# Attention units of a two-layer block: a new order of events in each unit, one burst for key blocks 0 and 1, and separate ways for q and k through DRAM

## The chip, the cores and the metric

The kernel runs on one core of a Trainium2 chip. The metric is the device time of one execution, in microseconds (us). TensorE is called PE, VectorE DVE, ScalarE ACT, GpSimd POOL; SP is the engine that only issues DMAs here.

## The reference

The input is 8 batches of 512 tokens with 128 channels. Mixtures of experts and attentions take turns, each on a layer norm of its input and with a residual. Only the attentions matter here:

```python
x = x + 0.5 * moe0(ln(x))
x = x + attn0(ln(x))          # keys and values from a stride-2 depthwise conv: 256 keys, no mask
x = x + 0.5 * moe0(ln(x))
x = x + 0.5 * ffn1(ln(x))     # ln once more, CAUSAL attention with residual, then its own mixture
x = x + attn1(ln(x))          # CAUSAL attention
x = x + 0.5 * ffn1(ln(x))     # as above
# attention, 16 heads of 8 channels:
att = einsum('bhqd,bhkd->bhqk', q, k) / sqrt(8)
out = einsum('bhqk,bhkd->bhqd', softmax(att), v) @ out_w + out_b
```

So one function `attention` is built four times: attn0 (with the conv, here "conv"), attn1f (causal, normed twice), attn1 (causal), and attn1f again.

## The kernel before, in words

**Units.** An attention is 32 units: batch `b` of 8 by head group `g` of 4, four heads each, `u = 4b + g`. Score and value matrices of one unit stay on the chip. For a unit PE computes score chunks (`score_chunk`, L327; 12 chunks in a causal stage, 8 in the conv one) in a ring of three PSUM banks, ACT takes the exponential of each (`pt`, L375), and PE multiplies the result with the values (`values`, L284: tile `vs`), one burst of matmuls per key block. With each score chunk PE also computes one tile of plain scores for the row maxima of unit u+2 (`max_tile`, L230; three more banks), which DVE reduces (L474). So a unit is a row of 12 or 8 pairs of a score chunk and a max tile.

**The loop of the row maxima.** The maxima of unit u+1 are transposed on PE in unit u (event `max_T`, L239), copied negated by ACT (event `nm`, L407), split in three bf16 parts on POOL (`max_split`, L556 to L562), and stored by SP (`put_max`, L634, three DMAs) as three extra rows of the queries `qa`, so that the score matmul subtracts them. Score chunk 0 of unit u+1 waits for these DMAs (semaphore `m_landed`).

**Other events.** `o_out` is ACT's copy of the value result to SBUF (`osb`, L413), `o_T` its transposes on PE (L296), which DVE divides by the sums (L482, L486). In units with g = 3 the next but one batch enters: `x_T` (transposes of the normed input `xa`, L248, copied by ACT to `xnT`), `q` (L254) and `k` (L261). At g = 1 `v` (L266) follows, at g = 0 the output of the batch before (`ctx_T` L303, `out` L310). POOL norms the entering batch in g = 2 (L572).

**One bank for many.** All of `max_T`, `x_T`, `q`, `k`, `v`, `o_T`, `ctx_T`, `out` use one PSUM bank, MISC. `take_misc` makes each user wait until the copy of the user before it is done.

**What sets the order.** The table `when` says after which pair of the unit each event stands; `order(u)` merges them in a list, and PE, ACT and DVE each run through this list in order. POOL and SP have their order written out by hand.

**Queries and keys through DRAM.** `q32` and `k32` are split in three bf16 parts each on POOL (`split`), written to DRAM by SP (`write_parts`, L616: six DMAs for q, six for k) and read back per head group in the layout that the score matmuls need (`load`, L626: two DMAs for `qa`, two for `ka`). The max tile 0 of unit u+2 waits for its group's load (`qk_landed`). SP issues the loads of batch b+1 in the units g = 0 (groups 0 and 1) and g = 1 (groups 2 and 3), each behind `put_max(u+1)`, and the writes of batch b+2 in g = 3.

```python
for i in range(NCH):
    plan.append(("score", i))
    if u + 2 < U:
        plan.append(("max", i))
    plan += [(name, n) for name, n in events if when[name] == i]
```

## Time and profile before

| | |
|---|---|
| median of 3 runs | 2505.59 us (2497.21 to 2508.5) |
| profiled execution | 2503.36 us |
| its span, first to last instruction | 2501.6 us, mean granted clock of TensorE 0.835 |
| PE busy | 1739.9 us (70%) |
| DVE, ACT, POOL busy | 1360.0, 1019.4, 909.6 us |
| attn0, from its first score to its last exponential | 226.2 to 529.5 us |
| attn1f, attn1, attn1f, the same | 737.5 to 1075.3, 1450.0 to 1774.7, 1833.4 to 2171.3 us |

The span is almost the time of the execution (1.8 us less). The shares are means over mixtures and attentions, so they say little about the attentions alone: these are the four stretches in the last two rows, 303, 338, 325 and 338 us of the span.

### The profile page before, as it was taken

How to read it: one execution, taken by the hardware profiler on the slowest of the kernel's cores; microseconds unless marked ns; L12 is line 12 of the kernel's file. 1: busy time of each engine (PE TensorE's matmuls, PEld its weight loads, DVE VectorE, ACT ScalarE, POOL GpSimd, SP SyncE). 2: the span in 40 equal slices, each digit the busy share in tenths (PEclk: the TensorE clock that was granted, in tenths of full speed). 3: DMA queues.
4: the chain of work that ended last, by engine and by line, in shares of the span. 5: the costliest groups of instructions: out<-in, count | busy, mean ns of one | idle time of the engine just before them, and what ended most of it. 6: DMA issues, size and time to landing. Idle time of an engine off the chain costs nothing. (4 is left out here: it accounts for less than half of the span.)

```text
span 2501.6 us, 47327 instructions
## 1 busy us (share of the span) xinstructions
PE 1739.9 (70%) x17550; PEld 1049.7 (42%) x17552; DVE 1360.0 (54%) x2997; ACT 1019.4 (41%) x2086; POOL 909.6 (36%) x1420
## 2 busy tenths in 40 slices
PE   3426777764368998953776389999589899746672
PEld 3322233333335555542555155555245555434451
DVE  5544566644356676757110577777367667583013
ACT  1112555531126666620211056666346666511220
POOL 1223434302334545102665234442153543005662
PEclk9965899966759999965888589999689999857886
DMA  6132222111432222110332432321033232012434
GB/s 195 49 103 77 59 59 69 49 50 31 122 89 66 79 79 62 44 51 13 90 69 60 118 85 72 87 71 54 27 86 93 56 85 72 2 51 54 75 75 122
DMA packets 223567, 178.23 MB, mean 71 GB/s; under 512 B 32968, under 2 KB 211280, under 8 KB 222977
## 3 DMA queue, kind: packets, MB, share of 16 engines
q1 hardware_dynamic: 213120, 157.50, 22.4%
q0 software_dynamic: 10240, 17.96, 3.7%
q8 instruction: 133, 2.18, 0.4%
q14 instruction: 74, 0.60, 0.1%
HBM read 104.47 MB, written 72.35 MB: 71 GB/s over the span
## 5 line engine op out<-in xcount | busy, mean ns | idle before, releaser
L474 DVE TENSOR_REDUCE mx<-PS 128x2 f32<-128x512 f32 (+3 forms) x1408 | 803.4, 614 | 375.2 <-PE PS L215 282.8
L375 ACT ACTIVATE pt<-PS 128x512 f32<-128x512 f32 (+2 forms) x1408 | 715.4, 533 | 447.9 <-PE PS L215 322.5
L327 PE MATMUL PS<-qa,ka 51*128 51x512 bf16 (+3 forms) x1792 | 502.3, 322 | 40.5 <-ACT pt L375 18.0
L230 PE MATMUL PS<-ka,qa 48*128 48x256 bf16 (+3 forms) x2048 | 515.8, 311 | 12.5 <-DMA ka<-k_parts 10.2
L284 PE MATMUL PS<-pt,vs 128*32 128x512 f32 (+3 forms) x3584 | 359.7, 494 | 1.9 <-ACT pt L375 1.7
L215 PE MATMUL PS<-mask_q,identh 64*128 64x128 bf16 (+1 forms) x3072 | 359.2, 209 | 0.0
L215 PE MATMUL PS<-mask_k,identh 64*128 64x64 bf16 (+1 forms) x3072 | 346.2, 204 | 0.0
L985 POOL DMA_INDIRECT pt<-xn_rows,idx x160 | 165.9, 1037 | 431.8 <-DVE idx L919 384.0
L327 PEld LDWEIGHTS PS<-qa,ka 51*128 51x128 bf16 x1792 | 166.0, 94 | 332.7 <-ACT pt L375 195.5
L215 PEld LDWEIGHTS PS<-mask_q,identh 64*128 64x128 bf16 x3072 | 278.2, 98 | 38.9 <-issue 11.0
L215 PEld LDWEIGHTS PS<-mask_k,identh 64*128 64x128 bf16 x3072 | 271.1, 96 | 44.5 <-issue 3.6
L556 POOL CAST nm<-nm 16x128 bf16<-16x128 f32 x128 | 36.2, 283 | 637.7 <-ACT nm L407 593.4
L811 ACT ACTIVATE pt<-PS,f1b 128x512 f32<-128x512 f32 x128 | 84.1, 687 | 383.5 <-PE PS L760 327.7
L994 POOL DMA_INDIRECT y_rows<-pt,idx x160 | 159.7, 998 | 152.9 <-DVE pt L954 110.4
L771 PE MATMUL PS<-pt 128*128 128x128 f32 x1280 | 184.8, 311 | 33.6 <-ACT pt L811 26.4
L771 PEld LDWEIGHTS PS<-pt 128*128 128x128 f32 x1280 | 178.2, 226 | 43.9 <-issue 26.2
L230 PEld LDWEIGHTS PS<-ka,qa 48*128 48x128 bf16 x2048 | 173.8, 95 | 35.9 <-DMA ka<-k_parts 15.6
L760 PE MATMUL PS<-pt 128*128 128x512 f32 (+1 forms) x384 | 156.2, 546 | 5.4 <-issue 2.4
L296 PE MATMUL PS<-ident,osb 128*128 128x128 f32 x512 | 84.4, 288 | 88.9 <-ACT osb L413 84.3
L248 PE MATMUL PS<-ident,xa 128*128 128x128 f32 x128 | 26.1, 338 | 171.2 <-DVE xa L138 149.8
L946 DVE COPY pt<-PS 128x512 f32<-128x512 f32 (+1 forms) x48 | 28.9, 603 | 201.5 <-PE PS L750 72.9
L954 DVE TENSOR_TENSOR pt<-PS,f1b 128x512 f32<-128x512 f32 x32 | 22.1, 692 | 190.3 <-remote 134.3
(188 smaller groups left out, 2206.7 us busy)
## 6 DMA issues: line engine op xcount, KB each, us to landing
pt<-in_f_w SPq DMA_DIRECT2D x96, 256.0 KB
q_parts<-parts SPq DMA_DIRECT2D x192, 128.0 KB, 2.4
qa<-q_parts SPq DMA_DIRECT2D x256, 96.0 KB, 2.3
k_parts<-parts SPq DMA_DIRECT2D x144, 128.0 KB, 2.4
ka<-k_parts SPq DMA_DIRECT2D x192, 96.0 KB, 2.4
pt<-y_rows SPq DMA_DIRECT2D x64, 256.0 KB, 5.3
xn_rows<-xn SPq DMA_DIRECT2D x32, 256.0 KB, 2.3
qa<-nm SPq DMA_DIRECT2D x384, 4.0 KB
```

The lines of the kernel that those rows point to most:

```text
L215: mm = pe.matmul(PS[:, bank, col + lo:col + hi], k.identh[half * HALF:(half + 1) * HALF, j, :], table[half * HALF:(half + 1) * HALF, j, lo ...
L230: mm = pe.matmul(PS[:, bank, i * n:(i + 1) * n], k.qa[rows, b % 2, g, h // 2, qb * P:(qb + 1) * P], k.ka[rows, b % 2, g, h // 2, 0:n], sta ...
L284: mm = pe.matmul(PS[32 * h:32 * h + 32, O_BANK, q0:S], k.vs[:, g, kb, h, :], k.pt[:, u % 2, at[c] + i * n:at[c] + (i + 1) * n], start=(kb ...
L296: mm = pe.transpose(PS[:, MISC, q * P:(q + 1) * P], k.osb[:, q * P:(q + 1) * P], k.ident[:, :])
L327: mm = pe.matmul(PS[:, bank, i * n:(i + 1) * n], k.ka[rows, b % 2, g, h // 2, kb * P:(kb + 1) * P], k.qa[rows, b % 2, g, h // 2, q0:S], st ...
L375: nc.scalar.activation(k.pt[:, u % 2, at[c]:at[c] + len(heads) * n], PS[:, SC_BANK + c % RING, 0:len(heads) * n], ACT.Exp, scale=SCORE_SCA ...
L474: nc.vector.tensor_reduce(out, PS[:, MX_BANK + t % RING, 0:len(heads) * n] .rearrange("p (h n) -> p h n", n=n), AX.X, ALU.max).then_inc(s. ...
L760: pe.matmul(PS[:, H_BANK + f, 0:capacity], k.w1[:, par, f * P:(f + 1) * P], k.xeT[:, par, 0:capacity], start=True, stop=True).then_inc(s.h ...
L771: mm = pe.matmul(PS[:, Y_BANK + par, t * P:(t + 1) * P], k.hT[:, par, f, t * P:(t + 1) * P], k.w2[:, par, f, :], start=(f == 0), stop=(f = ...
L811: nc.scalar.activation(k.hT[:, par, f, 0:capacity], PS[:, H_BANK + f, 0:capacity], GELU, bias=w.b1[:, bass.ds(e * FC + f, 1)]).then_inc(s. ...
L985: pool.indirect_dma_start(k.xe[:, e % 2, t, :], None, k.xn_dram[:, :], bass.IndirectOffsetOnAxis(k.idx[:, 0, n:n + 1], 0), bounds_check=T ...
L994: pool.indirect_dma_start(k.y_rows[:, :], bass.IndirectOffsetOnAxis(k.idx[:, 1, n:n + 1], 0), k.ys[:, e % 2, t, :], None, bounds_check=2 * ...
```

## The change

The two tables `when` are new: in both `x_T` goes behind pair 3, `o_out` ahead of `nm`, and `q`, `k`, `ctx_T`, `out` elsewhere. In the causal one, the values of key blocks 0 and 1 are one burst after pair 9 (before: one after pair 6, one after pair 9), and `o_T` stays after pair 5 alone. `max_T` and `nm` stand ahead of `ctx_T` and `out` in the list of events. The q and k parts get semaphores of their own and two DRAM buffers each; the split and the write of k of batch b+1 move from unit g = 3 of b-1 to unit g = 0 of b, its loads from g = 0 and 1 to g = 1 and 2. At the start of a stage DVE splits the first k, and SP stores the first maxima ahead of the loads of groups 2 and 3 and of the writes of batch 1.

```diff
-        when = {"x_T": 0, "value_p": 1, "max_T": 1, "nm": 2, "q": 3, "o_out": 3, "o_T": 5, "value0": 6, "k": 7,
-                "ctx_T": 7, "v": 7, "value1": 9, "out": 9}
-        early, late = ((0,), (1,)), (2, 3)
+        when = {"value_p": 1, "max_T": 1, "o_out": 2, "nm": 3, "x_T": 3, "o_T": 5, "q": 6, "ctx_T": 6, "k": 8, "v": 7,
+                "out": 8, "value0": 9}
+        early, late = ((0, 1),), (2, 3)
...
-        when = {"x_T": 0, "value_p": 1, "max_T": 1, "nm": 2, "q": 2, "o_out": 3, "o_T": 4, "value0": 5, "k": 5,
-                "ctx_T": 5, "v": 5, "out": 7}
+        when = {"value_p": 1, "max_T": 1, "o_out": 2, "nm": 3, "x_T": 3, "o_T": 5, "value0": 5, "q": 6, "ctx_T": 6,
+                "k": 7, "v": 6, "out": 7}
...
+        if u + 1 < U:
+            events += [("max_T", u + 1), ("nm", u + 1)]
         if u and g == 0:
             events += [("ctx_T", b - 1), ("out", b - 1)]
-        if u + 1 < U:
-            events += [("max_T", u + 1), ("nm", u + 1)]
...
+            def split_first_keys():
+
+                full, n = k.k32[:, 0:nk], nk
+                dve.wait_ge(*s.k_free.at(1))
+                hi, mid, lo = (k.parts[:, 1, j, 0:n] for j in range(3))
+                nc.vector.tensor_copy(hi, full).then_inc(s.sk_step.h, 1)
+                dve.wait_ge(*s.sk_step.at(1))
+                nc.vector.tensor_tensor(k.restk[:, 0:n], full, hi, ALU.subtract).then_inc(s.sk_step.h, 1)
+                dve.wait_ge(*s.sk_step.at(2))
+                nc.vector.tensor_copy(mid, k.restk[:, 0:n]).then_inc(s.sk_step.h, 1)
+                dve.wait_ge(*s.sk_step.at(3))
+                nc.vector.tensor_tensor(lo, k.restk[:, 0:n], mid, ALU.subtract).then_inc(s.kp_ready.h, 1)
...
-            for b in range(2):
-                norm(b)
-                if conv and b == 0:
-                    convolve(b)
-                if b == 0:
-                    value_rows(b)
+            norm(0)
+            if conv:
+                convolve(0)
+            norm(1)
+            split_first_keys()
+            value_rows(0)
...
-                if side == 0 and b >= 1:
-                    pool.wait_ge(*s.parts_written.at(16 * 2 * NPROD * b))
+                if b >= 1:
+                    pool.wait_ge(*(s.q_written if side == 0 else s.k_written).at(16 * WRITES * b))
...
             split(0, 0)
-            split(1, 0)
             for g in range(G):
                 spread(0, g)
             split(0, 1)
+            max_split(0)
             split(1, 1)
-            add_bias(0)
-            max_split(0)
-            add_bias(1)
             for u in range(U):
                 b, g = u // G, u % G
                 if u + 1 < U:
                     max_split(u + 1)
                 if g == 0 and b >= 1:
+                    if b + 1 < B:
+                        split(1, b + 1)
                     spread(b, 3)
+                if u < 2:
+                    add_bias(u)
                 if g >= 1 and b + 1 < B:
                     spread(b + 1, g - 1)
                 if g == 2 and b + 2 < B:
...
                     add_bias(b + 2)
                 if g == 3 and b + 2 < B:
                     split(0, b + 2)
-                    split(1, b + 2)
...
-            def write_parts(b):
-                if b >= 1:
+            def write_parts(b, side):
+                parts, n, scratch = ((Q_PARTS, S, k.q_dram), (K_PARTS, nk, k.k_dram))[side]
+                ready, written = ((s.qp_ready, s.q_written), (s.kp_ready, s.k_written))[side]
+                if b >= 2:
                     for g in range(G):
-                        sp.wait_ge(*s.qk_landed[g].at(64 * b))
-                for side, parts, n, scratch in ((0, Q_PARTS, S, k.q_dram), (1, K_PARTS, nk, k.k_dram)):
-                    sp.wait_ge(*s.pq_ready.at(2 * b + side + 1))
-                    for r, part in enumerate(parts):
-                        sp.dma_start(scratch[r, :, :, 0:n].rearrange("d h t -> h d t"),
-                                     k.parts[:, side, part, 0:n]).then_inc(s.parts_written.h, 16)
+                        sp.wait_ge(*s.qk_landed[g].at(64 * (b - 1)))
+                sp.wait_ge(*ready.at(b + 1))
+                for r, part in enumerate(parts):
+                    sp.dma_start(scratch[b % 2, r, :, :, 0:n].rearrange("d h t -> h d t"),
+                                 k.parts[:, side, part, 0:n]).then_inc(written.h, 16)
 
             def load(b, g):
-                sp.wait_ge(*s.parts_written.at(16 * 2 * NPROD * (b + 1)))
                 if b >= 2:
                     sp.wait_ge(*s.sc_full.at((4 * (b - 2) + g + 1) * NCH))
-                for arr, scratch, n in ((k.qa, k.q_dram, S), (k.ka, k.k_dram, nk)):
+                for arr, scratch, written, n in ((k.qa, k.q_dram, s.q_written, S), (k.ka, k.k_dram, s.k_written, nk)):
+                    sp.wait_ge(*written.at(16 * WRITES * (b + 1)))
                     for half in range(2):
-                        heads = scratch[:, :, g * HG:(g + 1) * HG, 0:n].rearrange("r d (s f) t -> (r d) f s t", f=2)
+                        heads = scratch[b % 2, :, :, g * HG:(g + 1) * HG, 0:n].rearrange("r d (s f) t -> (r d) f s t", f=2)
...
-            write_parts(0)
-            for g in range(G):
-                load(0, g)
-            write_parts(1)
+            for side in range(2):
+                write_parts(0, side)
+            load(0, 0)
+            load(0, 1)
             put_max(0)
+            load(0, 2)
+            load(0, 3)
+            write_parts(1, 0)
             for u in range(U):
                 b, g = u // G, u % G
                 if u + 1 < U:
                     put_max(u + 1)
-                if g < 2 and b + 1 < B:
-                    load(b + 1, 2 * g)
-                    load(b + 1, 2 * g + 1)
+                if b + 1 < B:
+                    if g == 0:
+                        write_parts(b + 1, 1)
+                    if g in (1, 2):
+                        load(b + 1, 2 * g - 2)
+                        load(b + 1, 2 * g - 1)
                 if g == 3 and b + 2 < B:
-                    write_parts(b + 2)
+                    write_parts(b + 2, 0)
...
-        k.q_dram = nc.dram_tensor("q_parts", (NPROD, D, H, S), BF16).ap()
-        k.k_dram = nc.dram_tensor("k_parts", (NPROD, D, H, S), BF16).ap()
+        k.q_dram = nc.dram_tensor("q_parts", (2, NPROD, D, H, S), BF16).ap()
+        k.k_dram = nc.dram_tensor("k_parts", (2, NPROD, D, H, S), BF16).ap()
```

**ACT in a plain unit of attn0 (g = 2), before and of the change.** `pt` is the exponential of a chunk, `nm` the copy of the maxima, `osb` that of the value result.

```order
L375 ACTIVATE pt<-PS 128x512 [waits pv_done,sc_full]
L375 ACTIVATE pt<-PS 128x512 [waits sc_full] x2
L407 ACTIVATE nm<-PS 16x128 [waits nm_ready,mT_full]
L375 ACTIVATE pt<-PS 128x512 [waits sc_full]
L413 ACTIVATE osb<-PS 128x512 [waits oT_full,pv_done]
L375 ACTIVATE pt<-PS 128x512 [waits sc_full] x4
```

```order
L376 ACTIVATE pt<-PS 128x512 [waits pv_done,sc_full]
L376 ACTIVATE pt<-PS 128x512 [waits sc_full] x2
L414 ACTIVATE osb<-PS 128x512 [waits oT_full,pv_done]
L376 ACTIVATE pt<-PS 128x512 [waits sc_full]
L408 ACTIVATE nm<-PS 16x128 [waits nm_ready,mT_full]
L376 ACTIVATE pt<-PS 128x512 [waits sc_full] x4
```

The copy of the maxima now stands behind one more exponential and the copy of the value result.

**PE in a unit of attn0 with g = 3, around the entry of a batch, before and of the change.** L327/L328 is a score chunk, L230/L231 a max tile, L248/L249 are the transposes `x_T`, L296/L297 those of `o_T`.

```order
L327 MATMUL PS<-qa,ka 128x512 [waits pt_ready,m_landed3]
L230 MATMUL PS<-ka,qa 128x256 [waits max_taken,qk_landed1]
L230 MATMUL PS<-ka,qa 128x256
L248 MATMUL PS<-ident,xa 128x128 [waits oT_free,xa_ready]
L248 MATMUL PS<-ident,xa 128x128 x3
L327 MATMUL PS<-qa,ka 128x512 [waits pt_ready]
```

```order
L328 MATMUL PS<-qa,ka 128x512 [waits pt_ready]
L231 MATMUL PS<-ka,qa 128x256 [waits max_taken]
L231 MATMUL PS<-ka,qa 128x256
L249 MATMUL PS<-ident,xa 128x128 [waits mT_free,xa_ready]
L249 MATMUL PS<-ident,xa 128x128 x3
L328 MATMUL PS<-qa,ka 128x512 [waits pt_ready]
L231 MATMUL PS<-ka,qa 128x256 [waits max_taken]
L231 MATMUL PS<-ka,qa 128x256
L328 MATMUL PS<-qa,ka 128x512 [waits pt_ready]
L231 MATMUL PS<-ka,qa 128x256 [waits max_taken]
L231 MATMUL PS<-ka,qa 128x256
L297 MATMUL PS<-ident,osb 128x128 [waits xT_free,o_free]
```

`x_T` waited for the reading of the last `o_T` (`oT_free`), and stood behind the unit's first pair; now it stands behind the fourth and waits for `nm` (`mT_free`), and `o_T` waits for the copy of `x_T`.

**SP in attn0, from the writes of a later batch to the first loads, before and of the change.** L616/L633 are writes, L626/L643 loads, L634/L651 the maxima.

```order
L616 DMA k_parts<-parts 16x8x256 [waits pq_ready]
L616 DMA k_parts<-parts 16x8x256 x5
L634 DMA qa<-nm 2x8x128 [waits nm_ready]
L634 DMA qa<-nm 2x8x128 x2
L626 DMA qa<-q_parts 48x2x512 [waits sc_full,parts_written]
L626 DMA qa<-q_parts 48x2x512
L626 DMA ka<-k_parts 48x2x256 x2
```

```order
L651 DMA qa<-nm 2x8x128 [waits nm_ready]
L651 DMA qa<-nm 2x8x128 x2
L633 DMA k_parts<-parts 16x8x256 [waits qk_landed3,qk_landed2,kp_ready,qk_landed1,qk_landed0]
L633 DMA k_parts<-parts 16x8x256 x5
L651 DMA qa<-nm 2x8x128 [waits nm_ready]
L651 DMA qa<-nm 2x8x128 x2
L643 DMA qa<-q_parts 48x2x512 [waits q_written,sc_full]
L643 DMA qa<-q_parts 48x2x512
L643 DMA ka<-k_parts 48x2x256 [waits k_written]
L643 DMA ka<-k_parts 48x2x256
```

The write of k now lies between the maxima of two units, and the loads behind the second of them, one unit later than before.

## Rows read from the trace of the kernel before

**Rows 1.** Window of attn0: start:end, us, busy us (instructions) by engine, PE clock, DMA share, GB/s.

```profile
183.00:535.00 352.00, 253.60 (x1624) 99.10 (x1624) 202.84 (x378) 179.34 (x353) 125.12 (x256) 0.82 0.20 56
```

**Rows 2.** Windows of attn0: batch 0, batches 1 to 5, batches 6 and 7.

```profile
226.20:264.70 38.50, 29.81 (x182) 10.87 (x178) 23.52 (x42) 21.02 (x43) 16.27 (x32) 0.78 0.16 43
264.70:462.00 197.30, 150.68 (x1022) 60.26 (x1021) 124.09 (x226) 111.50 (x220) 82.13 (x165) 0.89 0.23 62
462.00:529.50 67.50, 50.20 (x353) 19.26 (x352) 36.48 (x68) 40.84 (x81) 10.75 (x33) 0.87 0.12 32
```

**Rows 3.** Windows of attn0: g = 3, the next g = 0, and four units' sum.

```profile
372.20:383.30 11.10, 7.83 (x55) 3.02 (x54) 6.81 (x13) 6.74 (x13) 8.06 (x15) 1.00 0.04 11
383.30:392.50 9.20, 7.22 (x62) 3.64 (x60) 6.29 (x12) 5.64 (x11) 2.21 (x6) 1.00 0.45 121
sum 36.10, PE 26.36 PEld 11.28 DVE 25.02 ACT 22.27 POOL 16.42; mean PE 6.59 PEld 2.82 DVE 6.26 ACT 5.57 POOL 4.11
```

**Rows 4.** Timeline of a plain unit of attn0: start, us, engine, instruction, [idle before <-releaser].

```profile
487.96 0.39 PE L327 MATMUL PS<-qa,ka 51*128 51x512 bf16 x1 [0.91 <-ACT pt L375]
...
490.71 0.25 ACT L407 ACTIVATE nm<-PS 16x128 f32<-16x128 f32 x1
...
490.87 0.57 ACT L375 ACTIVATE pt<-PS 128x512 f32<-128x512 f32 x1
...
491.34 0.57 ACT L413 ACTIVATE osb<-PS 128x512 f32<-128x512 f32 x1
...
491.82 0.57 ACT L375 ACTIVATE pt<-PS 128x512 f32<-128x512 f32 x1
...
492.67 1.57 SPq L634 DMA_DIRECT2D qa<-nm  x3
...
495.38 0.39 PE L327 MATMUL PS<-qa,ka 51*128 51x512 bf16 x1 [0.90 <-ACT pt L375]
```

**Rows 5.** Timeline of SP in attn0 with g = 1, and the loads' landing.

```profile
476.75 1.59 SPq L634 DMA_DIRECT2D qa<-nm  x3
...
478.44 0.82 SPq L626 DMA_DIRECT2D qa<-q_parts  x2
...
479.30 0.90 SPq L626 DMA_DIRECT2D ka<-k_parts  x2
...
DMA to landing us min/median/max: 1.9/2.2/2.3
```

**Rows 6.** Windows of single units: attn1 g = 1, attn1 g = 3, attn1f g = 3 twice.

```profile
1584.10:1594.20 10.10, 9.44 (x143) 5.85 (x141) 7.72 (x16) 6.39 (x14) 1.69 (x5) 1.00 0.38 109
1603.20:1615.10 11.90, 11.04 (x143) 5.83 (x145) 7.31 (x15) 8.23 (x18) 7.41 (x12) 1.00 0.12 30
897.10:910.70 13.60, 11.10 (x143) 5.94 (x145) 7.22 (x15) 8.37 (x17) 10.21 (x16) 1.00 0.10 25
940.60:955.80 15.20, 12.62 (x144) 6.28 (x146) 7.36 (x15) 8.47 (x19) 10.35 (x16) 0.89 0.07 19
```

**Rows 7.** Timeline of a plain unit of attn1 (g = 2).

```profile
1593.72 0.38 PE L327 MATMUL PS<-qa,ka 51*128 51x512 bf16 x1
...
1597.68 0.66 PE L296 MATMUL PS<-ident,osb 128*128 128x128 f32 x4 [0.53 <-ACT osb L413]
...
1598.39 1.58 SPq L634 DMA_DIRECT2D qa<-nm  x3
...
1598.63 1.07 PE L284 MATMUL PS<-pt,vs 128*32 128x512 f32 x8
...
1601.11 0.85 PE L284 MATMUL PS<-pt,vs 128*32 128x384 f32 x8
...
1602.70 0.38 PE L327 MATMUL PS<-qa,ka 51*128 51x512 bf16 x1
```

**Rows 8.** Timeline of attn1f with g = 3: the transposes of the entering batch.

```profile
898.74 0.66 PE L248 MATMUL PS<-ident,xa 128*128 128x128 f32 x4 [1.71 <-POOL xa L572]
```

**Rows 9.** Timeline of the start of attn1f: the first score chunk.

```profile
736.69 0.60 PE L327 MATMUL PS<-qa,ka 51*128 51x512 bf16 x1 [2.11 <-DMA qa<-nm]
```

More of the change, by code:

```diff
@@ L54 @@
 KSC = MROW + 3
+WRITES = NPROD
 SC_BANK = 0
@@ L395, in copy @@
                     if n >= 1:
-                        act.wait_ge(*s.pq_ready.at(2 * n - 1))
+                        act.wait_ge(*s.qp_ready.at(n))
                     nc.scalar.activation(k.q32, PS[:, MISC, :], ACT.Identity, bias=w.qb).then_inc(s.q_free.h, 1)
@@ L400, in copy @@
                     if n >= 1:
-                        act.wait_ge(*s.pq_ready.at(2 * n))
+                        act.wait_ge(*s.kp_ready.at(n))
                     nc.scalar.activation(k.k32[:, 0:nk], PS[:, MISC, 0:nk], ACT.Identity, bias=w.kb).then_inc(s.k_free.h, 1)
@@ L527, in split @@
                 pool.wait_ge(*(s.q_free if side == 0 else s.k_free).at(b + 1))
-                if side == 0 and b >= 1:
-                    pool.wait_ge(*s.parts_written.at(16 * 2 * NPROD * b))
+                if b >= 1:
+                    pool.wait_ge(*(s.q_written if side == 0 else s.k_written).at(16 * WRITES * b))
+                n_before = 2 * b + side - (b >= 1)
                 hi, mid, lo = (k.parts[:, side, j, 0:n] for j in range(3))
                 pool.tensor_copy(hi, full).then_inc(s.sp_hi.h, 1)
-                pool.wait_ge(*s.sp_hi.at(2 * b + side + 1))
+                pool.wait_ge(*s.sp_hi.at(n_before + 1))
                 pool.tensor_tensor(k.rest[:, 0:n], full, hi, ALU.subtract).then_inc(s.sp_rest.h, 1)
-                pool.wait_ge(*s.sp_rest.at(2 * b + side + 1))
+                pool.wait_ge(*s.sp_rest.at(n_before + 1))
                 pool.tensor_copy(mid, k.rest[:, 0:n]).then_inc(s.sp_mid.h, 1)
-                pool.wait_ge(*s.sp_mid.at(2 * b + side + 1))
-                pool.tensor_tensor(lo, k.rest[:, 0:n], mid, ALU.subtract).then_inc(s.pq_ready.h, 1)
-                pool.wait_ge(*s.pq_ready.at(2 * b + side + 1))
+                pool.wait_ge(*s.sp_mid.at(n_before + 1))
+                done = s.qp_ready if side == 0 else s.kp_ready
+                pool.tensor_tensor(lo, k.rest[:, 0:n], mid, ALU.subtract).then_inc(done.h, 1)
+                pool.wait_ge(*done.at(b + 1))
             def spread(b, g):
@@ L658, in attention @@
         s.oT_full: U, s.oT_free: U, s.rec_done: U, s.vs_ready: U, s.sc_full: U * NCH, s.pt_ready: U * NCH,
-        s.sp_hi: 2 * B, s.sp_rest: 2 * B, s.sp_mid: 2 * B, s.pq_ready: 2 * B, s.parts_written: 16 * 2 * NPROD * B,
+        s.sp_hi: 2 * B - 1, s.sp_rest: 2 * B - 1, s.sp_mid: 2 * B - 1, s.qp_ready: B, s.kp_ready: B, s.sk_step: 3,
+        s.q_written: 16 * WRITES * B, s.k_written: 16 * WRITES * B,
     }
@@ L1077, in __init__ @@
         self.sp_hi, self.sp_rest, self.sp_mid = new("sp_hi"), new("sp_rest"), new("sp_mid")
-        self.pq_ready = new("pq_ready")
-        self.parts_written = new("parts_written")
+        self.sk_step = new("sk_step")
+        self.qp_ready, self.kp_ready = new("qp_ready"), new("kp_ready")
+        self.q_written, self.k_written = new("q_written"), new("k_written")
         self.mT_full, self.mT_free = new("mT_full"), new("mT_free")
@@ L1160, in program @@
         k.q32, k.k32 = sb("q32", [S])[:, :], sb("k32", [S])
-        k.rest = sb("rest", [S])
+        k.rest, k.restk = sb("rest", [S]), sb("restk", [S])
         k.parts = sb("parts", [2, 3, S], BF16)
```

## The prediction

> **What bounds the kernel now.** I read the windows of the stages first. attn0 has PE busy for 253.6 of 352 us [rows 1]: there the engines wait for each other, and a longer chain of waits shows in the time. Its batches 1 to 5 take 197.3 us, 39.5 each, at a granted clock of 0.89 [rows 2]; four units in a row at full clock take 36.1 us [rows 3]. So falls of the clock to its lower level cost about 3.4 us a batch before.
>
> The timeline of a plain attn0 unit shows what paces it [rows 4]. Score chunk 0 starts at 487.96, the copy of the maxima (`nm`) at 490.71, the first DMA of `put_max` at 492.67, the next unit's chunk 0 at 495.38. The unit takes 7.42 us: 2.75 to `nm`, 1.96 for copy, split and issue, 2.71 from the issue to the chunk. The row puts the last wait, 0.90 us, down to an exponential; but chunk 0 also needs the third of those DMAs, which is issued 1.05 us after the first, and I take the loop of the maxima as what ends last. That is a choice: if the exponential were the limit, moving `nm` would cost nothing.
>
> A plain causal unit takes 8.98 us (1593.72 to 1602.70) [rows 7], its g = 1 unit has PE busy 9.44 of 10.10, its g = 3 unit 11.04 of 11.90 [rows 6]. Here PE itself is the bound, and the loop has slack: `put_max` starts 4.67 after chunk 0, and 2.71 later makes 7.4, 1.6 before the next unit.
>
> **The change in attn0.** *The maxima.* The order of ACT shows `nm` behind one more exponential and the copy `osb`. Their pitches are 0.47 (490.87 to 491.34) and 0.48 (491.34 to 491.82) [rows 4], so `nm` is 0.95 later, `put_max` at 5.66 and the next chunk 0 at 8.37. Nothing else in that loop moves. A plain unit goes from 7.42 to about 8.4; bounds 0 (exponentials pace) and +0.95.
>
> *The loads.* The order of SP shows them one unit later, behind the `put_max` of g = 1. From the first DMA of that `put_max` to the last load of a group: issues from 478.44 to 480.20 against 476.75, the group's last at about 479.75, and 2.2 us to land [rows 5], so 5.2 us. With `put_max` at 5.66 the group has landed 10.9 us after chunk 0 of g = 1. Max tile 0 of g = 2 needs it and stands right behind chunk 0, at 8.4: PE stands still for 2.5 us. What is queued there is the whole unit, as PE runs its list in order: chunk 1, the maxima, the next `nm`. Before, the loads had a unit more, and this wait was hidden.
>
> *The entry.* `x_T` now waits for `nm`, `o_T` for the copy of `x_T`, and `q` for the reading of `o_T`. On the other side k's split and write leave g = 3: before, SP wrote q and k one after the other into the next unit, and held up that unit's `put_max`, so g = 0 took 9.2 us [rows 3]. I leave g = 3 at 11.1 as before [rows 3] (bounds 10.5, if the later `x_T` hides behind the longer loop, and 11.7, a plain unit of 8.4 with the old surplus of 3.3), and take 8.9 for g = 0, between 8.4 (loop alone) and 9.4 (q's write still in the way).
>
> Per batch: 8.9 + 10.9 + 8.4 + 11.1 = 39.3, against 36.1 at full clock: +3.2. I let the falls of the clock cost what they cost before. Batches 1 to 5: 5 x 3.2 = +16. Batches 6 and 7 took 67.5 us [rows 2]; batch 6 has the load's wait and a longer loop but no entry (+2.8), batch 7 the loop alone (+1.7): +4.5. Batch 0 gets the wait too, and the quicker start below: 0. attn0: **+20.5**.
>
> **The change in a causal stage.** *One burst.* Eight matmuls over 512 columns take 1.07, over 384 columns 0.85 [rows 7]: 0.22 for 128 columns, so 0.88 and 0.66 for the columns, and 0.2 for each burst. One burst saves 0.2 (bounds 0.1 and 0.3) in 25 of 32 units that I count outside the entry: -5.0.
>
> *The entry.* In the plain unit `o_T` starts 3.96 after chunk 0, after 0.53 idle, released by `osb` [rows 7]. The same three copies (`nm`, exponential, `osb`) end there whichever comes first; so `nm` ends at 3.9 now, `o_T` starts as before, and in g = 3 `x_T` waits until then. PE has done six pairs at 3.43; at about 0.42 a pair (a chunk alone is 0.38) it comes to `x_T` after four at 2.6, and idles 1.35. `o_T` then waits about 0.1 for the copy of `x_T`, and `q` 0.5 for DVE's reading of `o_T`. Busy 11.04 less 0.2, plus 1.95 of waits and 0.1 of gaps: 12.9, against 11.9 in attn1 [rows 6]: six entries, +6.0 (bounds +1 and +12). In attn1f `x_T` waits now for POOL's norm, 1.71 us, and starts at 898.74, 1.64 after the unit's begin [rows 6, 8]; at 3.9 that norm is long done. So from 13.6 to 12.9 four times, and twice from 15.2, where the clock fell to 0.89 [rows 6], to 12.9: -7.4 (bounds 0 and -11).
>
> *The loads.* `put_max` at 4.67 + 0.95 = 5.6, landed 5.2 to 5.6 later, as the keys are twice as many; 11.0 against a g = 1 unit of 10.1 less 0.1: +1.0, seven batches, +7.0 (bounds +0.8 and +1.4 each).
>
> *The rest.* `ctx_T` stands one pair behind `o_T`, before two: a pair less cover, 0.4 in seven units, +2.8. The start: chunk 0 waits 2.11 us for the first maxima [rows 9], which were stored behind the write of batch 1's parts; they go ahead of it now: -2.1. DVE's split of the first k lies in the time in which SP writes q, and is costed at nothing; without that cover its four passes over 512 columns, at 0.48 each like an exponential of that width [rows 4], would be some 2 us a stage.
>
> attn1: -5.0 + 6.0 + 7.0 + 2.8 - 2.1 = **+8.7**. attn1f, each: -5.0 - 7.4 + 7.0 + 2.8 - 2.1 = **-4.7**. The three causal stages together: -0.7.
>
> **Sum.** 20.5 - 0.7 = +19.8. The profiled execution took 2503.4 us, so 2523.2; it lies 2.2 under the median of the runs, well inside the 0.5% (12.5 us) that a measurement of this kernel can tell from no change.
>
> **Two rules beside the rows.** For the load of a group the rows show 5.2 us from the issue ahead of it to its landing, 2.2 of them after its own issue [rows 5]. The Trainium skill, "DMA: Bandwidth & Descriptors", section "Rules for kernel authors", says to issue a DMA early and to wait for it late, since the fixed cost then overlaps with compute. This change does the opposite with the loads. The section "Anatomy of one DMA — SWDGE (gpsimd) path" fits one DMA of GpSimd's path by about 2.0 us and the bytes over 436 GB/s. With the third `put_max` DMA 1.05 us after the first that is an estimate of 3.05 instead of the row's 2.71, a loop of 8.7, and 0.34 x 24 units = 8 us more, 2531; these DMAs are SP's, and the row decides.
>
> **The rivals.**
> *The loads land in time.* The other side, faster. Everything that I add in g = 1 hangs on SP reaching the loads 2.5 us too late in attn0 and 1.0 too late in a causal stage. If it comes to them that much sooner, 7 x 2.5 + 21 x 1.0 = 38.5 us are gone: 2485. For it: the separate semaphores let the `qa` loads go before k is written, and in the causal stage 1.0 of 11 us decides. Against: SP still stands in `put_max` first, and the issues behind it are counted from rows of the same instructions.
>
> *The clock holds in attn0, or the loop doesn't pace it.* At full clock the 3.4 us a batch are saved, over six batches 20.4: 2503. If the exponentials pace, g = 0, g = 2 and g = 3 lose 0.95 less, 2.85 x 7 = 20: the same 2503. For it: the wait in rows 4 is put down to an exponential. Against: a longer wait of PE hardly keeps the clock up.
>
> *The clock falls at `x_T` in the causal stages.* An attn1f entry with a wait of 1.7 us ahead of `x_T` [rows 8] came with a clock of 1.00 four times and of 0.89 twice, and the fall cost 1.6 us [rows 6]. With 1.35 us of idle and then 0.5 in each of 18 entries, at 1.5 us each, the time grows by 27: 2550. Four of six such waits passed without a fall, and this speaks against it. The Trainium skill, "TensorE: Matmul & The Clock Gate", section "A second HAM failure mode: psum-queue depth-cycling", tells of short idles between groups of matmuls between which the clock swings from one level to the other. By that the time would be this rival's 2550; the trace agrees in part, with those two units of six.
>
> **How the numbers follow.** The sum as it stands has 0.57, the loads in time 0.13, the held clock or the wrong pace 0.15, the falling clock 0.15. The forecast is **2523 us**. Its own range, from the bounds of the entry, of the burst and of g = 0 and g = 3, is 2508 to 2540. The range 2500 to 2552 takes in the second and the third rival, and leaves out the first and the ends. Faster by over 0.5% (below 2493) is the first rival, 0.13, and a little of the low tail: 0.15. Within 0.5% (to 2518) are the second rival and the lower part of the main case, 0.29. Slower: the rest, 0.56.
>
> **What would show it.** In the profile after: plain attn0 units of about 8.4 us, `nm` behind `osb`; max tile 0 of g = 2 with a wait for the load of `ka`, 2.5 us in attn0 and 1.0 in the causal stages, in seven batches of each; `x_T` released by `nm` after some 1.4 us; causal g = 3 units of 12.9 in attn1 and attn1f alike; one value burst per unit after pair 9, plain causal units of 8.8; the first chunk's wait gone. The prediction is wrong if attn0 isn't some 20 us longer, or if attn1 isn't longer and attn1f shorter; above all if the max tiles don't wait for loads, or if the granted clock of the stages moves by more than 0.03.

## The result, and the profile after

The changed kernel took 2570.8 us in the median of 8 runs (2564.33 to 2580.38), the one before 2503.68 in 8 runs beside it: a ratio of 1.0271 (95% interval 1.0249 to 1.0292). That is 67 us slower, where 20 were forecast, and outside the range. The profiled execution took 2582.26 us, its span is 2580.5.

Windows from the first exponential of each attention to its last, first of the kernel before, then of the changed one (columns as in [rows 1]):

```profile
226.20:529.50 303.30, 230.69 (x1553) 90.39 (x1549) 184.10 (x334) 173.35 (x343) 109.15 (x230) 0.87 0.19 53
737.50:1075.30 337.80, 304.79 (x4330) 176.91 (x4325) 224.48 (x436) 219.43 (x471) 137.76 (x254) 0.98 0.23 64
1450.00:1774.70 324.70, 302.00 (x4332) 176.17 (x4326) 224.54 (x436) 218.28 (x471) 119.10 (x230) 0.99 0.24 66
1833.40:2171.30 337.90, 304.86 (x4329) 177.17 (x4325) 224.52 (x436) 219.43 (x471) 137.75 (x254) 0.98 0.23 64
```

```profile
219.10:558.40 339.30, 243.98 (x1554) 92.11 (x1554) 184.70 (x334) 170.59 (x343) 112.09 (x232) 0.82 0.19 52
761.90:1104.70 342.80, 299.69 (x4332) 180.88 (x4332) 222.82 (x436) 216.60 (x471) 139.94 (x256) 0.99 0.25 68
1473.10:1827.00 353.90, 310.42 (x4332) 186.00 (x4332) 223.25 (x436) 216.28 (x471) 121.72 (x232) 0.95 0.24 66
1883.10:2249.70 366.60, 325.74 (x4332) 191.07 (x4332) 223.61 (x436) 217.86 (x471) 139.96 (x256) 0.91 0.23 64
```

The stages grew by 36, 5, 29 and 29 us, 99 in all; the gaps ahead of them shrank by about 20. PE ran the same matmuls, yet was busy 1179.8 us instead of 1142.3: 37 us net are slower matmuls, all in the stages whose granted clock fell (0.87 to 0.82, 0.99 to 0.95, 0.98 to 0.91); in the first attn1f, at 0.99, PE was busy 5 us less. The other 62 are idle time. attn1f shows both faces of one code: 343 us at 0.99 the first time, 367 at 0.91 the second.

The timeline of a plain unit of attn0 answers [rows 4]:

```profile
512.86 0.39 PE L328 MATMUL PS<-qa,ka 51*128 51x512 bf16 x1 [0.56 <-DMA qa<-nm]
...
515.93 0.59 ACT L414 ACTIVATE osb<-PS 128x512 f32<-128x512 f32 x1
...
516.40 0.60 ACT L376 ACTIVATE pt<-PS 128x512 f32<-128x512 f32 x1
516.88 0.25 ACT L408 ACTIVATE nm<-PS 16x128 f32<-16x128 f32 x1
...
518.85 1.59 SPq L651 DMA_DIRECT2D qa<-nm  x3
...
521.58 0.39 PE L328 MATMUL PS<-qa,ka 51*128 51x512 bf16 x1 [2.14 <-DMA qa<-nm]
```

`osb` stands first, `nm` starts 4.02 after chunk 0 instead of 2.75 (0.95 is the order, 0.3 the later exponential ahead of it), and the next chunk waits 2.14 us, now put down to the stored maxima themselves. From the first of those DMAs to the chunk it is 2.73, as before (2.71). My estimate of 3.05 from the Trainium skill ("DMA: Bandwidth & Descriptors", section "Anatomy of one DMA — SWDGE (gpsimd) path"), whose fit is for GpSimd's DMAs, does not hold for these of SP.

Max tile 0 behind the late loads, and what score chunks and max tiles waited for in attn0 (us in all, times), of the change and then of the kernel before:

```profile
415.77 0.40 PE L231 MATMUL PS<-ka,qa 48*128 48x256 bf16 x4 [2.30 <-DMA ka<-k_parts]
```

```profile
  DMA qa<-nm: 37.7, 25
  DMA ka<-k_parts: 19.5, 8
```

```profile
  ACT pt L375: 14.9, 23
  DMA qa<-nm: 1.1, 2
```

Before, no max tile waited for a load, and almost no chunk for the maxima.

In attn1f, `x_T` waits for `nm` (against POOL in [rows 8]), and the g = 3 unit answers [rows 6] in two ways:

```profile
796.34 0.63 PE L249 MATMUL PS<-ident,xa 128*128 128x128 f32 x4 [1.57 <-ACT nm L408]
```

```profile
792.50:805.70 13.20, 10.88 (x146) 5.96 (x143) 7.32 (x16) 8.36 (x18) 9.46 (x14) 1.00 0.19 55
1912.10:1929.80 17.70, 15.59 (x146) 7.39 (x143) 7.50 (x16) 8.63 (x18) 9.48 (x14) 0.71 0.27 74
```

The same unit of the same code, with a wait of 1.57 and of 1.56 us, takes 13.2 at full clock and 17.7 where the clock fell. The fall costs 4.5 us, three times the wait.

### The profile page after: what moved, and what is told of

Same layout as the page of the kernel before. It is cut to its first block and busy times, and to the rows that moved or that the text cites. A ratio compares the mean times of both kernels' runs of the same rounds, so it can differ in the third digit from the quotient of the medians.

```text
span 2580.5 us, 47391 instructions
## 1 busy us (share of the span) xinstructions
PE 1776.1 (69%) x17550; PEld 1077.9 (42%) x17552; DVE 1362.7 (53%) x3013; ACT 1011.4 (39%) x2086; POOL 896.6 (35%) x1404
## 5 line engine op out<-in xcount | busy, mean ns | idle before, releaser
L231 PE MATMUL PS<-ka,qa 48*128 48x256 bf16 (+3 forms) x2048 | 520.6, 318 | 57.2 <-DMA ka<-k_parts 54.9
L328 PE MATMUL PS<-qa,ka 51*128 51x512 bf16 (+3 forms) x1792 | 516.3, 332 | 52.8 <-DMA qa<-nm 37.7
L216 PE MATMUL PS<-mask_q,identh 64*128 64x128 bf16 (+1 forms) x3072 | 364.7, 211 | 0.0
L216 PE MATMUL PS<-mask_k,identh 64*128 64x64 bf16 (+1 forms) x3072 | 355.0, 207 | 0.0
L285 PE MATMUL PS<-pt,vs 128*32 128x512 f32 (+3 forms) x3584 | 349.3, 503 | 1.3 <-ACT pt L376 1.2
L216 PEld LDWEIGHTS PS<-mask_k,identh 64*128 64x128 bf16 x3072 | 277.7, 98 | 45.6 <-issue 7.5
L328 PEld LDWEIGHTS PS<-qa,ka 51*128 51x128 bf16 x1792 | 169.7, 96 | 273.7 <-issue 136.3
L231 PEld LDWEIGHTS PS<-ka,qa 48*128 48x128 bf16 x2048 | 174.2, 97 | 85.9 <-DMA ka<-k_parts 66.7
L249 PE MATMUL PS<-ident,xa 128*128 128x128 f32 x128 | 24.8, 326 | 180.5 <-DVE xa L139 135.8
L285 PEld LDWEIGHTS PS<-pt,vs 128*32 128x32 f32 x3584 | 92.9, 113 | 117.5 <-issue 68.9
L297 PE MATMUL PS<-ident,osb 128*128 128x128 f32 x512 | 87.6, 297 | 68.4 <-ACT nm L408 60.0
```

What stands on the lines that cost most here:

```text
L216: mm = pe.matmul(PS[:, bank, col + lo:col + hi], k.identh[half * HALF:(half + 1) * HALF, j, :], table[half * HALF:(half + 1) * HALF, j, lo ...
L231: mm = pe.matmul(PS[:, bank, i * n:(i + 1) * n], k.qa[rows, b % 2, g, h // 2, qb * P:(qb + 1) * P], k.ka[rows, b % 2, g, h // 2, 0:n], sta ...
L285: mm = pe.matmul(PS[32 * h:32 * h + 32, O_BANK, q0:S], k.vs[:, g, kb, h, :], k.pt[:, u % 2, at[c] + i * n:at[c] + (i + 1) * n], start=(kb ...
L297: mm = pe.transpose(PS[:, MISC, q * P:(q + 1) * P], k.osb[:, q * P:(q + 1) * P], k.ident[:, :])
L328: mm = pe.matmul(PS[:, bank, i * n:(i + 1) * n], k.ka[rows, b % 2, g, h // 2, kb * P:(kb + 1) * P], k.qa[rows, b % 2, g, h // 2, q0:S], st ...
```

## The experiments

Ratios are to the kernel before in the same runs, with 95% intervals. Two theories first: **A**, the late loads cost most; **B**, the tables do.

**Loads early again.**

```diff
-                    if b + 1 < B:
-                        split(1, b + 1)
...
+                    split(1, b + 2)
...
-                    if g == 0:
-                        write_parts(b + 1, 1)
-                    if g in (1, 2):
-                        load(b + 1, 2 * g - 2)
-                        load(b + 1, 2 * g - 1)
+                    if u == 0:
+                        write_parts(1, 1)
+                    if g in (0, 1):
+                        load(b + 1, 2 * g)
+                        load(b + 1, 2 * g + 1)
...
                     write_parts(b + 2, 0)
+                    write_parts(b + 2, 1)
```

> The changed kernel with k's split and write back in g = 3 and the loads back in g = 0 and 1 (all else as changed: tables, start, DRAM buffers). Theory A (the late loads cost most of the 67 us, by PE standing still and by the clock that falls after it): the waits of max tile 0 for a load are gone, 7 x 2.5 + 21 x 1.0 = 38 us, and the clock falls behind them, some 20 us more: about 2513. Theory B (the tables cost most: nm and x_T later): only the 38 us at most come back, the falls of the clock at x_T, at g = 3 and in the last batch stay: 2535 to 2555.

2559.0 us, 1.0247 (1.0203 to 1.0291): B, a little above its range. The waits for loads are gone, save in the first batches. But in attn0 both writes now lie ahead of `put_max`, and the next chunk waits for it; SP's issues, then PE:

```profile
353.68 3.79 SPq L632 DMA_DIRECT2D q_parts<-parts  x6
357.65 3.73 SPq L632 DMA_DIRECT2D k_parts<-parts  x6
361.42 1.68 SPq L650 DMA_DIRECT2D qa<-nm  x3
```

```profile
364.23 0.61 PE L328 MATMUL PS<-qa,ka 51*128 51x512 bf16 x1 [5.17 <-DMA qa<-nm]
```

So the late k write spares g = 0 about 4 us (13.9 against 9.8), and the late load costs g = 2 about as much. In the causal stages 12 of the 18 entries ran at a lower clock here, 4 in the change; so the loads' price cannot be read from this run alone.

**The tables of before, in the changed kernel.**

```diff
-        when = {"value_p": 1, "max_T": 1, "o_out": 2, "nm": 3, "x_T": 3, "o_T": 5, "q": 6, "ctx_T": 6, "k": 8, "v": 7,
-                "out": 8, "value0": 9}
-        early, late = ((0, 1),), (2, 3)
+        when = {"x_T": 0, "value_p": 1, "max_T": 1, "nm": 2, "q": 3, "o_out": 3, "o_T": 5, "value0": 6, "k": 7,
+                "ctx_T": 7, "v": 7, "value1": 9, "out": 9}
+        early, late = ((0,), (1,)), (2, 3)
...
-        when = {"value_p": 1, "max_T": 1, "o_out": 2, "nm": 3, "x_T": 3, "o_T": 5, "value0": 5, "q": 6, "ctx_T": 6,
-                "k": 7, "v": 6, "out": 7}
+        when = {"x_T": 0, "value_p": 1, "max_T": 1, "nm": 2, "q": 2, "o_out": 3, "o_T": 4, "value0": 5, "k": 5,
+                "ctx_T": 5, "v": 5, "out": 7}
```

In the list of events `ctx_T` and `out` stand ahead of `max_T` again, as before.

> The changed kernel with both tables, the order of the events and the two bursts of before; the late loads and the new start stay. Theory A: in attn0 put_max at 4.7 and 5.2 for the load make 9.9 against a g = 1 unit of 8.1, so 1.8 us of waiting in seven batches and clock falls stay; in the causal stages 4.7 + 5.4 = 10.1 just fits: 2515 to 2530. Theory B: what the tables cost is gone and the start's gain of about 20 us stays: 2485 to 2500.

2501.6 us, 1.0003 (0.9977 to 1.003). B, though a little above its range: what the late loads cost and the start gains about cancel.

**The new tables alone, in the kernel before** (the edit above the other way).

> The kernel before with the two new tables, the new order of events and the one burst alone; loads, writes and start as before. Theory A: the loop in attn0 costs up to 0.95 in some 24 units and the entries of attn1 6 us, 2510 to 2530. Theory B: the falls of the clock come with the tables, 2503 + 67 + 20 (no quicker start) - 38 (no late loads) = 2550 or more, with units of over 16 us at x_T in the causal stages.

2570.9 us, 1.0284 (1.025 to 1.0318): the whole loss. Theory A falls.

**The new start alone, in the kernel before.** Loads and writes as in the first experiment, tables as in the second.

> The kernel before with the new start, the separate semaphores and the two DRAM buffers alone: tables, bursts and the places of loads and writes as before. Both theories: the starts of the four stages are some 2 to 7 us shorter each, as in the profile of the change, 20 us in all, and nothing else moves: 2484. If it stays at 2503, the gain at the starts is paid back in the first units.

2492.5 us, 0.9969 (0.9939 to 0.9998). By the ratio that is 8 of the 20 us expected. In the profile, an execution of 2484.9 us, the gaps are some 23 us shorter and the first units of the stages 8 longer (attn1f's first takes 11.2 us instead of 8.2); what takes the rest in the median is not shown.

Which event of the tables? **C**, `x_T`'s place; **D**, `nm` behind `osb`. Four runs, three of them edits of the changed kernel:

**x_T first** (the causal line; the conv table has the same edit, here and below).

```diff
-        when = {"value_p": 1, "max_T": 1, "o_out": 2, "nm": 3, "x_T": 3, "o_T": 5, "q": 6, "ctx_T": 6, "k": 8, "v": 7,
+        when = {"value_p": 1, "max_T": 1, "o_out": 2, "nm": 3, "x_T": 0, "o_T": 5, "q": 6, "ctx_T": 6, "k": 8, "v": 7,
```

> The changed kernel with x_T behind pair 0 again in both tables; nm stays behind osb, all else as changed. Theory C (x_T's wait for nm, and the falls of the clock behind it, cost most): causal g = 3 units go from about 13 (17 with a fall) to about 12, in 18 entries 18 x 1.2 = 22 us, and some 16 us of falls, and attn0 gains a few: about 2525. Theory D (the later nm costs most, by the loop in attn0 and the later put_max ahead of the late loads): those waits are untouched, only the 22 us at most come back: 2550 or more.

2593.7 us, 1.0348 (1.0299 to 1.0397): worse, against C. It is no clean test in attn1f, where POOL's norm is late again for the transposes, 14.2 us over 5 waits, or 2.8 each (1.7 before):

```profile
  POOL xa L588: 14.2, 5
```

In attn1 and attn0, where `x_T` found its data, entries got shorter by 0.7 us and by about 1. That `x_T`'s place is not the cause is shown by the swap alone, below, where it stands at its old place.

**nm first.**

```diff
-        when = {"value_p": 1, "max_T": 1, "o_out": 2, "nm": 3, "x_T": 3, "o_T": 5, "q": 6, "ctx_T": 6, "k": 8, "v": 7,
+        when = {"value_p": 1, "max_T": 1, "o_out": 3, "nm": 2, "x_T": 3, "o_T": 5, "q": 6, "ctx_T": 6, "k": 8, "v": 7,
```

> The changed kernel with nm behind pair 2 and o_out behind pair 3 again in both tables; x_T stays behind pair 3, all else as changed. Theory D: attn0's plain units go from 8.5 back to 7.5 or 7.8, the waits of max tile 0 for loads in the causal stages (1.07) go to about 0.1, the falls of the clock behind them go too: 2515 to 2530. Theory C: x_T then waits for nm only until 2.95 instead of 3.9, which takes most of its wait of 1.5 us as well; under C the g = 3 units get shorter by about 1 us and lose their falls, but attn0's plain units and the load waits give nothing: 2530 to 2550. The two differ in where the time comes back.

2484.7 us, 0.9917 (0.989 to 0.9944): 86 us less than the change, by two numbers in each table, and 0.8% faster than before. D, and more than it expected. The waits in attn0 and the four stages:

```profile
  DMA qa<-nm: 21.0, 20
  DMA ka<-k_parts: 20.4, 8
```

```profile
219.00:529.80 310.80, 228.01 (x1554) 88.84 (x1554) 183.15 (x334) 169.62 (x343) 112.38 (x232) 0.88 0.21 57
730.80:1064.70 333.90, 300.48 (x4332) 181.24 (x4332) 222.94 (x436) 215.86 (x471) 139.99 (x256) 0.98 0.25 70
1435.30:1767.90 332.60, 300.33 (x4332) 180.96 (x4332) 223.06 (x436) 214.74 (x471) 121.66 (x232) 0.98 0.25 70
1823.80:2157.10 333.30, 301.27 (x4332) 181.12 (x4332) 223.03 (x436) 215.70 (x471) 139.99 (x256) 0.98 0.25 70
```

The loads are waited for as long as in the change (20.4 against 19.5 us); the maxima 17 us less, and the clock is back at 0.88 and 0.98 in every stage. `x_T` waits 0.61 per entry, and all 12 entries of attn1f take 12.2, at full clock.

**The conv table of before.**

The edit is the second part of that of "the tables of before".

> The changed kernel with the conv table of before; the causal table, the order of events, late loads and start as changed. attn0 was 36 us longer in the profile of the change and 11 longer with all tables of before, so by the sum of the parts 25 us come back: 2546. If the stages were tied by the clock (a slow attn0 carrying over), more; if the causal table costs it all, nothing.

2551.6 us, 1.0187 (1.0136 to 1.0238), near the 2546 of the sum of the parts.

**The new start and one burst, in the kernel before** (`"value0": 9`, `early, late = ((0, 1),), (2, 3)`).

> The kernel before with the new start (separate semaphores, two DRAM buffers) and one value burst at pair 9 in the causal table; every other event, the loads and the writes at their old places. By the plain causal unit of the change (8.78 against 8.97) the burst gives 0.2 us in 32 units of three stages: 19 us less than the new start alone, which had 2492 (0.997 of before): 2473, 0.989. If the burst gives back its gain elsewhere (a longer wait of the next unit, or falls of the clock), no more than the start alone.

2493.6 us, 0.9957 (0.9928 to 0.9985): plain causal units take 8.72, as expected, but attn1f's entries fell in clock nine times of twelve in the profile (15.2 to 16.0 for 13.8), where four did before, and the gain of the burst doesn't show in the time.

**Put together.** The new start, the loads early, the conv table and the order of events of before, and this causal table:

```diff
+        when = {"x_T": 0, "value_p": 1, "max_T": 1, "nm": 2, "q": 3, "o_out": 3, "o_T": 5, "k": 7,
+                "ctx_T": 7, "v": 7, "value0": 9, "out": 9}
+        if twice:
+            when.update({"x_T": 3, "q": 6, "k": 8})
         early, late = ((0, 1),), (2, 3)
```

> Put together from what the runs so far show: new start, loads and k's writes at their old places, the conv table of before; in the causal table nm ahead of osb, one burst, and x_T behind pair 3 (q 6, k 8) in attn1f alone. By the stages' lengths in the profiles (attn0 302, attn1f 326 twice, attn1 320, against 303, 338, 325, 338 before) and 20 us at the starts: 2503 - 30 - 20 = 2455, 0.98. If the start pays its gain back in the first units, as it did alone (0.997), 2465 to 2475.

2458.8 us, 0.9837 (0.9797 to 0.9877), as expected.

**osb directly ahead of nm.**

```diff
-        when = {"value_p": 1, "max_T": 1, "o_out": 2, "nm": 3, "x_T": 3, "o_T": 5, "q": 6, "ctx_T": 6, "k": 8, "v": 7,
+        when = {"value_p": 1, "max_T": 1, "o_out": 2, "nm": 2, "x_T": 3, "o_T": 5, "q": 6, "ctx_T": 6, "k": 8, "v": 7,
```

> The changed kernel with nm behind pair 2, where osb now stands directly ahead of it: nm is late by osb alone, 0.48 us instead of 0.95, all else as changed. Theory D (the later nm costs nearly all of the change's loss): plain attn0 units of 8.0, x_T's wait in the causal stages 1.1 (between 0.61 and 1.57), and a time between the 2485 of nm first and the 2571 of the change: 2505 to 2545. A rival (the order of osb and nm counts, not the time: the unit in which osb stands first is slow whatever the delay): 2560 or more.

2496.9 us, 0.9965 (0.9938 to 0.9992): below the range that D gave, and far below the rival's. Half the delay costs 12 of the 86 us, but that is net of a gain that I had not counted: `osb` is done so early that `o_T` (L297) follows without a wait (0.53 before, [rows 7]). Plain causal units take 8.44 against 8.72 in "nm first"; in 26 units of three stages that is 22 us, so by estimate the half delay itself costs some 34. ACT, then PE, in attn1:

```profile
1595.17 0.59 ACT L414 ACTIVATE osb<-PS 128x512 f32<-128x512 f32 x1
1595.64 0.25 ACT L408 ACTIVATE nm<-PS 16x128 f32<-16x128 f32 x1
```

```profile
1596.04 0.63 PE L297 MATMUL PS<-ident,osb 128*128 128x128 f32 x4
```

**nm first, loads early.** The edits of the first experiment and of "nm first".

> nm behind pair 2 and o_out behind pair 3, x_T behind pair 3, and the loads and k's writes at their old places; the rest as changed. With the late loads this had 2485, and max tile 0 waited some 2 us in attn0, with falls of the clock that made that unit 12.1 to 13.3 instead of 7.6. If the late loads cost what those units show, 7 x 4.7 = 33 us come back, less what the write of k costs in g = 0 (13.9 instead of 9.8 with the early loads and nm late, 4.1 x 6 = 25): 2475 to 2480. In the causal stages some 6 us. If the writes hold put_max up as long as before, no gain.

2470.5 us, 0.9876 (0.9839 to 0.9913): 14 us less than with late loads by the medians, 10 by the ratios, whose intervals just overlap. That is about their price once `nm` is in time. In the profiles all of it lies in the causal stages; in attn0 (310.4 us against 310.8) the early write of k takes back what the loads give. It agrees with the Trainium skill ("DMA: Bandwidth & Descriptors", section "Rules for kernel authors"), that a DMA is issued early and waited for late.

**nm first, x_T first.**

> nm behind pair 2, o_out behind pair 3, and x_T behind pair 0 in both tables; late loads and the rest as changed. In attn1f x_T then waits again for POOL's norm (1.7 us before): 13.7 and more for 12.2 in 12 units, 18 to 30 us with falls; in attn1 and attn0 x_T without a wait: 0 to 6 us less. About 2505. If x_T's place costs nothing when nm is first, 2485.

2515.2 us, 1.0063 (1.0032 to 1.0095): `x_T` behind pair 3 is worth some 30 us when `nm` is in time, by attn1f's entries (14.2 to 17.4 against 12.2).

**The swap alone, in the kernel before.**

```diff
-        when = {"x_T": 0, "value_p": 1, "max_T": 1, "nm": 2, "q": 3, "o_out": 3, "o_T": 5, "value0": 6, "k": 7,
+        when = {"x_T": 0, "value_p": 1, "max_T": 1, "nm": 3, "q": 3, "o_out": 2, "o_T": 5, "value0": 6, "k": 7,
...
-        when = {"x_T": 0, "value_p": 1, "max_T": 1, "nm": 2, "q": 2, "o_out": 3, "o_T": 4, "value0": 5, "k": 5,
+        when = {"x_T": 0, "value_p": 1, "max_T": 1, "nm": 3, "q": 3, "o_out": 2, "o_T": 4, "value0": 5, "k": 5,
```

> The kernel before with nm behind pair 3 and o_out behind pair 2 in both tables, and nothing else but q behind pair 3 in the conv table (behind pair 2 it would wait for a later nm forever). Theory D in its strong form (the swap suffices by itself): attn0's loop 0.95 longer in some 24 units, q waits for nm in 18 causal entries, and the falls of the clock that go with such waits: 2540 to 2570. In its weak form (it costs only because x_T at pair 3 and the late loads hang on nm): the loop and the entries alone, 2510 to 2530.

2572.5 us, 1.0287 (1.0245 to 1.0328): the swap suffices. Windows of the four stages, attn0's waits (1.1 before), and those of `x_T` in the first attn1f (10.3 in 6 before):

```profile
226.40:560.50 334.10, 254.25 (x1553) 95.84 (x1549) 185.33 (x334) 173.48 (x343) 108.75 (x230) 0.79 0.17 48
766.10:1119.50 353.40, 308.69 (x4331) 178.29 (x4326) 224.54 (x436) 219.26 (x471) 137.44 (x254) 0.96 0.22 61
1494.30:1827.60 333.30, 303.76 (x4330) 177.34 (x4325) 224.66 (x436) 218.09 (x471) 118.87 (x230) 0.98 0.23 65
1885.30:2238.10 352.80, 308.60 (x4331) 178.17 (x4326) 224.49 (x436) 219.35 (x471) 137.43 (x254) 0.96 0.22 61
```

```profile
  DMA qa<-nm: 19.6, 11
```

```profile
  POOL xa L572: 15.5, 6
```

Without a late load, attn0 loses 31 us and the causal stages 16, 9 and 15; `q` has taken `x_T`'s part there, and waits 1.3 to 1.7 us for `nm` in each entry. In attn1f POOL's norm, behind the later split of the maxima, comes later for `x_T` too, 2.6 us a wait for 1.7. The clock goes with it: of the 18 causal entries (six in each causal stage) 4 ran at a lower clock before, 10 here and 15 with the tables alone, but none in "nm first" or with `osb` directly ahead of `nm`.

**nm first in the conv table alone.**

```diff
-        when = {"value_p": 1, "max_T": 1, "o_out": 2, "nm": 3, "x_T": 3, "o_T": 5, "value0": 5, "q": 6, "ctx_T": 6,
+        when = {"value_p": 1, "max_T": 1, "o_out": 3, "nm": 2, "x_T": 3, "o_T": 5, "value0": 5, "q": 6, "ctx_T": 6,
```

> The changed kernel with nm behind pair 2 and o_out behind pair 3 in the conv table alone; the causal table as changed. With nm first in both tables the profile had attn0 28 us shorter than the change, and the three causal stages 9, 21 and 33. If the shares add up: 2571 - 28 = 2543, and the rest, some 58 us, is the causal stages'. If the falls of the clock in the causal stages are a matter of the run and not of nm: below 2520.

2560.9 us, 1.023 (1.0184 to 1.0275). Neither forecast: attn0 is 25 us shorter in the profile, the whole only 10 in the median. The three causal stages, the same code, took 1084 us there, 1063 in the profile of the change, 1054 in that with the old conv table: how often the clock falls in them differs from run to run by more than the share that I wanted to read. The division between the stages stays open to some 15 us.

**The fastest, with osb directly ahead of nm** in the causal table of "put together":

```diff
-        when = {"x_T": 0, "value_p": 1, "max_T": 1, "nm": 2, "q": 3, "o_out": 3, "o_T": 5, "k": 7,
+        when = {"x_T": 0, "value_p": 1, "max_T": 1, "nm": 2, "q": 3, "o_out": 2, "o_T": 5, "k": 7,
```

> The fastest so far (0.984) with osb directly ahead of nm, both behind pair 2, in the causal table. In the run with nm half way plain causal units took 8.44 instead of 8.72, since o_T found its data earlier; in about 25 units of three stages that is 20 us: 2439, 0.975. If the half later nm makes x_T and the loads wait instead, as much is lost in 18 entries of attn1f and attn1 (0.45 each, 8 us): 2447.

2448.9 us, 0.9787 (0.9734 to 0.984): the fastest median, with plain causal units of 8.43; the interval overlaps that of 0.9837, so the gain of this last step is likely and not shown.

## Why the prediction was wrong

*Right in mechanism, and near in size.* `nm` behind `osb` and the loop: full-clock plain units of attn0 8.5 (forecast 8.4), up to 8.7 in the row above. Late loads: 2.4 us a wait in attn0 (2.5), about 1.2 in attn1, between 0.5 and 1.9 in the causal stages (1.0). Plain causal units 8.78 (8.8). Entries at full clock 12.97 in attn1 and 13.15 in attn1f (12.9), released by `nm` after 1.57 (1.35). `ctx_T`: 11.12 for 10.75, +0.37 (+0.2 with the burst).

*Mis-sized.* The start: forecast -2.1 a stage; the gaps shrank by 7.1, 4.5, 6.3 and 2.6, and the first units, longer by 2.7, 2.1, 0.6 and 1.0, gave a third back. The burst: forecast -0.2 in 25 units of a causal stage, but those with g = 1 took 10.11 for 10.17. A causal unit that waits for a load is 1.3 us longer than a plain one at full clock (1.0).

*The step that failed* is the sentence "I let the falls of the clock cost what they cost before". Where it stands, in attn0, the sum nearly held; batch 0, batches 1 to 5, and 6 and 7 of the change against [rows 2]:

```profile
219.10:265.30 46.20, 31.21 (x185) 10.80 (x185) 23.60 (x42) 20.83 (x42) 14.13 (x28) 0.75 0.23 63
265.30:481.00 215.70, 155.40 (x1023) 61.21 (x1020) 124.60 (x225) 109.55 (x221) 82.45 (x166) 0.85 0.21 57
481.00:558.40 77.40, 57.38 (x354) 20.10 (x349) 36.50 (x67) 40.22 (x82) 15.51 (x40) 0.79 0.12 33
```

Batches 1 to 5 grew by 18.4 us (forecast 16), the last two by 9.9 (4.5), and the first by what the gap ahead of it lost. That the middle came out so near was in part luck. Units with g = 0 took 9.8 us at full clock (8.9, bounds to 9.4), but their falls went (four of five before, clocks of 0.96 to 1.00 now); units with g = 2, all at full clock before, now fell in every batch and took 12.4 on average (10.9).

In the causal stages, where the sum has no fall of the clock at all, it failed: with the gaps ahead they grew by 50 us, forecast -0.7. By estimate from their units some 36 of the 50 are falls. Four entries of the second attn1f took 17.0 to 17.6 for 13.15 (+16). The last batches of attn1 and of the second attn1f took 6 us more each (+12; last unit 11.7 for 8.4, at a clock of 0.54 and 0.52). Three units that wait for loads took 12.1 to 12.7 for some 10.1 (+7). The last batch of attn1, before and of the change:

```profile
1737.20:1774.70 37.50, 33.72 (x455) 18.52 (x451) 16.45 (x35) 25.67 (x57) 4.43 (x13) 0.95 0.01 3
```

```profile
1783.50:1827.00 43.50, 40.17 (x451) 22.18 (x445) 16.08 (x34) 25.43 (x57) 4.43 (x13) 0.76 0.01 2
```

The granted clock moved by more than 0.03 in three stages, and attn1f got longer and not shorter; the prediction had named both as signs that it is wrong.

I had priced such falls as a rival, 27 us in the causal stages at 1.5 each with 0.15. The price was about 4 each in the entries. Its argument against, "four of six such waits passed without a fall", read only the first wait of an entry. All three of an attn1f entry, before and of the change (the first of each stands in [rows 8] and above):

```profile
902.13 1.10 PE L254 MATMUL PS<-xnT,afwq 128*128 128x512 f32 x2 [0.61 <-ACT nm L407]
904.10 0.63 PE L296 MATMUL PS<-ident,osb 128*128 128x128 f32 x4 [0.26 <-ACT q L397]
```

```profile
797.93 0.63 PE L297 MATMUL PS<-ident,osb 128*128 128x128 f32 x4 [0.35 <-ACT xnT L390]
799.32 1.10 PE L255 MATMUL PS<-xnT,afwq 128*128 128x512 f32 x2 [0.41 <-DVE ctx L487]
```

They add up to 2.6 us before and to 2.3 in the change, and 4 of 12 entries of attn1f fell either way, at 1.5 us each before and at about 4 now. So the waits of an entry alone tell neither whether the clock falls nor what it costs. The Trainium skill's section "A second HAM failure mode: psum-queue depth-cycling" ("TensorE: Matmul & The Clock Gate") tells of a clock that swings between its levels with short idles; the trace agrees, with entries at 1.00 and at 0.71 for the same wait.

*The weights.* I gave the late loads the largest single wait and treated the swap as 0.95 us a unit. The runs show the reverse: the loads early in the change 12 us (the intervals overlap), the swap undone 86, the swap alone +70. All of what I counted for the swap (the loop in attn0, the later `put_max` ahead of the loads, the wait of `x_T`) was there; that its waits and the clock go together, and that POOL's norm hangs on it as well, was not.

*Open.* Why the same unit falls in the second attn1f and not in the first, and why a fall now costs more; no run told this apart. That the swap brings falls is shown by the runs, by what way is not.

## What to carry to other kernels

Put the small copy that starts a long chain (split, DMA, next unit) ahead of the large copy beside it: about one us of delay in one instruction of ACT per unit cost 70 to 86 us here, as three kinds of PE work hung on it. It need not stand first at any price: with `osb` directly ahead of `nm`, half the delay, the fastest kernel here lost nothing that the runs show. Where waits of PE grow in a kernel whose clock already falls at times, price the falls at the longest that the trace shows, and treat "as often as before" as the optimistic end. When several edits are bundled, take them back one at a time: here parts worth 1.6% (0.9837) lay beside the one that cost 3%.
